# The second routing in two chains of four tiles, the first chunk's products in order of arrival, and one subtraction on GpSimd

## What was changed

There are three parts. In the first chunk of the folding, the products are put in the order in which the pieces of the two matrices arrive. The subtraction that yields the low part of the second low-rank matrix (`b2_lo`) moves from VectorE to GpSimd, where it stands ahead of the additions of the bias, and the first addition of the bias now comes after the last gating; on VectorE three of the sums for tiles 4 to 7 (`c10_out`) come ahead of the first gating. The second routing becomes two chains of four tiles, with other operations of VectorE between their steps, and TensorE works on the rows of the first four tiles between the two turns.

```diff
--- before.py
+++ after.py
@@ -279,12 +279,16 @@
                 pool.wait_ge(x_lo_done, g + 1)
                 nc.gpsimd.tensor_tensor(a01, a01, s_kept[:, S2, g], ALU.subtract).then_inc(s_summed, 1)
 
+            pool.wait_ge(b2_hi_done, 1)
+            pool.wait_ge(c10_done, 1)
+            nc.gpsimd.tensor_tensor(b2_lo[:, :], b2_f[:, :], b2_hi[:, :].bitcast(F32),
+                                    ALU.subtract).then_inc(b2_lo_done, 1)
+            pool.wait_ge(hg_done, 4)
             pool.wait_ge(bias_in, 16)
             pool.wait_ge(left_added, 2)
             nc.gpsimd.tensor_tensor(sums[:, 0:HALF_T, RIGHT:], sums[:, 0:HALF_T, RIGHT:],
                                     bias_all[:, RIGHT:].unsqueeze(1).to_broadcast([P, HALF_T, LEFT_OUT]),
                                     ALU.add).then_inc(bias_added, 1)
-            pool.wait_ge(hg_done, 4)
             for t in range(HALF_T, TILES):
                 pool.wait_ge(c11_done, t - HALF_T + 1)
                 pool.wait_ge(left_added, t // PER_SECOND + 1)
@@ -403,8 +407,9 @@
             nc.scalar.copy(sums[:, 0:HALF_T, 0:RIGHT],
                            bias_all[:, 0:RIGHT].unsqueeze(1).to_broadcast([P, HALF_T, RIGHT])).then_inc(bias_put, 1)
             hgt_high(0, 1)
-            exp(3, 0, TILES)
+            exp(3, 0, HALF_T)
             hgt_high(1, 0)
+            exp(4, HALF_T, TILES)
             hgt_high(1, 1)
 
         @block.vector
@@ -624,12 +629,10 @@
             weigh(1, 0, HALF_T)
             s_split_low(S4)
             gate(0, HALF_T)
-            dve.wait_ge(b2_hi_done, 1)
-            nc.vector.tensor_tensor(b2_lo[:, :], b2_f[:, :], b2_hi[:, :].bitcast(F32),
-                                    ALU.subtract).then_inc(b2_lo_done, 1)
+            for t in range(HALF_T - 1):
+                c10_out(t)
             gated(0, 0, H1)
-            for t in range(HALF_T):
-                c10_out(t)
+            c10_out(HALF_T - 1)
             dve.wait_ge(c10_done, HALF_T)
             first_logits(HALF_T, TILES)
             settle()
@@ -643,30 +646,35 @@
             gated(0, 1, H1)
             c11_out(0)
             h2_out(0)
+            left_out(0)
             hgt_low(0, 1)
-            c11_out(1)
-            c11_out(2)
             h2_out(1)
-            left_out(0)
-            left_out(1)
-            c11_out(3)
             logits2 = found[:, :, LOGITS2:LOGITS2 + E]
             dve.wait_ge(h2_added, 2)
             maxima(logits2, 0, HALF_T)
+            c11_out(1)
+            compare(logits2, 0, HALF_T)
+            left_out(1)
+            count_equal(0, HALF_T)
+            c11_out(2)
+            choose(0, HALF_T)
+            weigh(3, 0, HALF_T)
+            c11_out(3)
+            gate(0, HALF_T)
+            gated(1, 0, H2)
             h2_out(2)
             h2_out(3)
             dve.wait_ge(h2_added, TILES // PER_SECOND)
             maxima(logits2, HALF_T, TILES)
-            compare(logits2, 0, TILES)
-            count_equal(0, TILES)
-            choose(0, TILES)
-            weigh(3, 0, TILES)
-            gate(0, TILES)
-            gated(1, 0, H2)
+            compare(logits2, HALF_T, TILES)
+            left_out(2)
+            count_equal(HALF_T, TILES)
+            hgt_low(1, 0)
+            choose(HALF_T, TILES)
+            weigh(4, HALF_T, TILES)
+            left_out(3)
+            gate(HALF_T, TILES)
             gated(1, 1, H2)
-            left_out(2)
-            left_out(3)
-            hgt_low(1, 0)
             hgt_low(1, 1)
 
             def tile_out(t):
@@ -721,16 +729,25 @@
 
             passes = ((False, False), (False, True), (True, False))
 
-            for h in range(2):
-                pe.wait_ge(m_hi_done, 1 + h)
-                for b in range(KC):
-                    if h == 0:
-                        pe.wait_ge(s_hi_done, 1 + b * P // S0_CUT)
-                    folding(b, 0, False, False, True, False, (h,))
-            for h in range(2):
-                pe.wait_ge(m_lo_done, 1 + h)
-                for b in range(KC):
-                    folding(b, 0, False, True, False, False, (h,))
+            here, later = range(S0_CUT // P), range(S0_CUT // P, KC)
+            pe.wait_ge(m_hi_done, 1)
+            pe.wait_ge(s_hi_done, 1)
+            for b in here:
+                folding(b, 0, False, False, True, False, (0,))
+            pe.wait_ge(m_lo_done, 1)
+            for b in here:
+                folding(b, 0, False, True, False, False, (0,))
+            pe.wait_ge(s_hi_done, 2)
+            for b in later:
+                folding(b, 0, False, False, True, False, (0,))
+            pe.wait_ge(m_hi_done, 2)
+            for b in range(KC):
+                folding(b, 0, False, False, True, False, (1,))
+            for b in later:
+                folding(b, 0, False, True, False, False, (0,))
+            pe.wait_ge(m_lo_done, 2)
+            for b in range(KC):
+                folding(b, 0, False, True, False, False, (1,))
             for b in range(KC):
                 pe.wait_ge(s_lo_done, 1 + b * P // S0_CUT)
                 folding(b, 0, True, False, False, False)
@@ -877,19 +894,26 @@
             p3(1)
             p3(2)
             p3(3)
-            for t in range(HALF_T):
-                from_hg1(t, False, False)
+            from_hg1(0, False, False)
+            from_hg1(1, False, False)
             turn(1, 0)
-            turn(1, 1)
+            from_hg1(2, False, False)
+            from_hg1(3, False, False)
             pe.wait_ge(h2_added, TILES // PER_SECOND)
             pe.wait_ge(left_added, 3)
             from_hg1(4, True, False)
+            pe.wait_ge(b2_lo_done, 1)
+            pe.wait_ge(hgt_lo_done, 3)
+            from_hg2(0, False, True).then_inc(lora_summed, 1)
+            from_hg2(1, False, True).then_inc(lora_summed, 1)
+            turn(1, 1)
+            from_hg2(2, False, True).then_inc(lora_summed, 1)
+            from_hg2(3, False, True).then_inc(lora_summed, 1)
             pe.wait_ge(left_added, 4)
             from_hg1(5, True, False)
-            pe.wait_ge(b2_lo_done, 1)
-            for t in range(HALF_T + 2):
-                pe.wait_ge(hgt_lo_done, 3 + t // PER_TURN)
-                from_hg2(t, False, True).then_inc(lora_summed, 1)
+            pe.wait_ge(hgt_lo_done, 4)
+            from_hg2(4, False, True).then_inc(lora_summed, 1)
+            from_hg2(5, False, True).then_inc(lora_summed, 1)
             from_hg2(6, True, False)
             from_hg1(6, False, True).then_inc(lora_summed, 1)
             for h, (a, b) in enumerate(LAST_HALVES):
```

## The computation

```python
def cond(x, ids, W, Wr, A, B):                 # first layer
    base = jnp.einsum('btd,od->bto', x, W)
    logits = jnp.einsum('btd,ed->bte', x, Wr) + 5.0 * one_hot(ids, 8)[:, None, :]
    topw, topi = jax.lax.top_k(logits, 2)
    gates = jnp.sum(one_hot(topi, 8) * softmax(topw)[..., None], axis=-2)
    h = jnp.einsum('btd,erd->bter', x, A)
    return base + 2.0 * jnp.einsum('bter,bte,eor->bto', h, gates, B)

def ffn(x, W_base, b_base, W_router, lora_A, lora_B):   # second layer
    probs = softmax(xf @ W_router.T)
    topk_p, topk_i = jax.lax.top_k(probs, 2)
    topk_p = topk_p / jnp.sum(topk_p, axis=-1, keepdims=True)
    w = jnp.sum(one_hot(topk_i, 8) * topk_p[..., None], axis=1)
    h = jnp.einsum('td,erd->ter', xf, lora_A)
    lora_out = jnp.einsum('ter,eor,te->to', h, lora_B, w) * 2.0
    return x @ W_base.T + b_base + lora_out

return x + ffn(cond(x, ids, ...), ...)         # x is (8, 128, 512) f32
```

## Baseline

| | before |
|---|---|
| median of 3 runs | 72.5 us (72.38 to 72.78) |
| profiled execution | 72.73 us, span 70.9 us |
| TensorE busy | 67.3 us (95%) |
| VectorE busy | 57.6 us (81%) |
| ScalarE busy | 29.5 us (42%) |
| GpSimd busy | 21.4 us (30%) |
| chain that ended last | TensorE 54%, VectorE 35%, issue 6% |

### Its profile

One profiled execution on the slowest core, in us unless ns is written; L12 is line 12 of the kernel. 1 busy time (PEld: TensorE's weight loads), 2 busy tenths in 40 slices (PEclk: granted clock), 3 DMA queues, 4 the chain that ended last, 5 costly groups with the idle time before them and its releaser, 6 DMA issues.

```text
span 70.9 us, 1146 instructions
## 1 busy us (share of the span) xinstructions
PE 67.3 (95%) x414; PEld 65.2 (92%) x414; DVE 57.6 (81%) x136; ACT 29.5 (42%) x54; POOL 21.4 (30%) x20
## 2 busy tenths in 40 slices
PE   5999999999999999999999999999999999999950
PEld 5989999999999999999999999999899996888940
DVE  1075899936589999999999999998699989779760
ACT  0640356407992458998998500191300102400000
POOL 4000000399999997000000000000005100998000
PEclk9999999999999999999999999999999999999997
DMA  0889999996000000000000000000000000009974
GB/s 0 254 311 327 391 408 401 414 369 241 19 0 0 0 0 0 0 9 0 5 0 0 0 0 0 0 0 0 0 0 9 0 0 0 0 5 363 373 274 173
DMA packets 3989, 7.71 MB, mean 109 GB/s; under 512 B 528, under 2 KB 1808, under 8 KB 3984
## 3 DMA queue, kind: packets, MB, share of 16 engines
q1 hardware_dynamic: 3696, 7.31, 27.6%
q10 hardware_dynamic: 288, 0.33, 1.3%
HBM read 5.54 MB, written 2.10 MB: 108 GB/s over the span
## 4 chain that ended last, share of the span: by engine, by line
PE 54%; DVE 35%; issue 6%; ACT 1%; DVEq 0%
PE ps L716 26%; PE ps L795 11%; PE ps L766 9%; DVE wm_lo L477 5%; PE ps L693 4%; PE ps L790 3%; DVE found L506 3%; DVE turn_f L571 2%; DVE found L500 2%; DVE t_lo L482 2%; DVE x_f L511 2%; DVE top L520 2%; DVE x_lo L579 2%; DVE x_lo L441 2%; DVE found L587 1%
## 5 line engine op out<-in xcount | busy, mean ns | idle before, releaser
L284 POOL TENSOR_TENSOR x_f<-x_f,bias_all 128x480 f32<-128x480 f32 x1 | 1.2, 1227 | 25.9 <-DVE x_f L593 25.9
L766 PE MATMUL ps<-t_hi,wm_hi 128*128 128x392 f32 x24 | 8.3, 345 | 0.0
L766 PE MATMUL ps<-t_lo,wm_hi 128*128 128x392 f32 x24 | 8.2, 341 | 0.0
L766 PE MATMUL ps<-t_hi,wm_lo 128*128 128x392 f32 x24 | 8.2, 341 | 0.0
L274 POOL TENSOR_TENSOR wm_f<-x_f 128x512 f32<-128x512 f32 x2 | 3.7, 1852 | 12.0 <-DMA x_f<-xt 12.0
L716 PE MATMUL ps<-wm_hi 128*128 128x256 f32 (+1 forms) x32 | 6.7, 335 | 0.0
L291 POOL TENSOR_TENSOR x_f<-x_f,bias_all 128x512 f32<-128x512 f32 x4 | 5.1, 1302 | 5.1 <-DVE x_f L593 5.1
L716 PE MATMUL ps<-wm_lo,wm_hi 128*128 128x256 f32 (+1 forms) x32 | 5.9, 311 | 0.0
L716 PE MATMUL ps<-wm_hi,wm_lo 128*128 128x256 f32 (+1 forms) x32 | 5.8, 309 | 0.0
L716 PEld LDWEIGHTS ps<-wm_hi 128*128 128x128 f32 x32 | 5.6, 205 | 0.3 <-ACT wm_hi L300 0.3
L674 DVE TENSOR_TENSOR x_f<-ps,x_f 128x512 f32<-128x512 f32 x7 | 4.7, 690 | 1.2 <-PE ps L795 1.1
(11 more groups left out here) (112 smaller groups left out, 184.0 us busy)
## 6 DMA issues: line engine op xcount, KB each, us to landing
x_f<-xt SPq DMA_DIRECT2D x4, 512.0 KB, 9.6
out<-x_f SPq DMA_DIRECT2D x7, 256.0 KB, 2.0
wm_f<-wm SPq DMA_DIRECT2D x3, 580.0 KB, 6.7
c_f<-ar SPq DMA_DIRECT2D x1, 272.0 KB, 10.3
wm_f<-s SPq DMA_DIRECT2D x2, 128.0 KB, 3.0
turn_f<-s_late SPq DMA_DIRECT2D x1, 256.0 KB, 7.8
bias_all<-bias SPq DMA_DIRECT2D x1, 256.0 KB, 10.7
b_f<-b SPq DMA_DIRECT2D x1, 256.0 KB, 10.3
```

The source lines that it names most:

```text
L766: mm = nc.tensor.matmul(ps[:, bank, 0:SIDE], left(low_x, t, c), right(low_r, c), start=(clears and c == 0 and n == 0), stop=(c == 1 and n ...
```

## On the chip

Run time went up by 1.9%.

The changed kernel took 73.88 us (median of 4 runs, 73.42 to 74.31) against 72.48 us (72.38 to 72.78): ratio 1.0191, interval 1.0149 to 1.0233, or about 1.4 us slower. The profiled execution took 74.04 us with a span of 72.2 us.

What follows compares the result with a forecast made beforehand. TensorE was taken to bound the kernel. The chains' 2.3 us delay less 1.9 us of moved work gave 0.4 us lost, earlier gains included; rounded down for what interleaving hides: 72.8 us, range 72.1 to 73.4.

Steps and rivals of the forecast that it cites:

- the wait of TensorE at the last turn: Second routing: TensorE, its moved work done, stands idle nearly 1 us, against 0.41 for VectorE before the first turn now.
- the net loss of the two chains: Second routing: second gating some 2.3 us later, less 1.9 us of moved TensorE work, 0.4 us lost, earlier gains included.
- The low part on GpSimd: Ahead of the first routing's second half: VectorE loses about 0.6 us of work; TensorE gains about 0.3, VectorE keeps about that.
- TensorE's 0.29 us wait at the first routing's second turn: At 49.85 us in the kernel before: this wait goes when the low part moves to GpSimd.
- The end: Last row additions on VectorE: they bunch but stay just behind TensorE; no size was given.
- The first chunk: Folding, products ordered by arrival: TensorE may leave the first chunk about 0.4 us earlier; 0.1 us was booked.
- the late block's bank: TensorE's late block needs a bank freed by VectorE's subtraction, done at 19.00 us; it starts at 19.12 already.
- The other way out: Second routing: interleaving hides latencies better, second gating near 61 us, no wait, 72.0 us; faster by over 0.5% had 0.26.

## Review

### Why the prediction was wrong

The prediction forecast 72.8 us, 0.3 more than before, and at most 73.4; measured were 73.88, 1.4 more. It had the direction right, and the wait of TensorE at the last turn. Two steps failed: the net loss of the two chains was put at 0.4 us and TensorE ended 0.84 later, and the stores behind the last row addition were not in the sum and cost 0.42.

**The main cause** is the split of the second routing. With that part alone put back to one chain of eight tiles, and the other two kept, the kernel took 0.9974 of the time before (0.9938 to 1.0009). With the split alone on the old kernel the trace grew by 1.3 us from the first routing's first gate row to the end; with the whole change it grew by 1.2. Two chains of four cost VectorE more than one of eight, since a step costs nearly as much with half the tiles: in the kernel before, the last four steps ahead of a gating took 0.88 us with four tiles (48.22 to 49.10) and 1.01 with eight (57.45 to 58.46). Two row additions, a low part and a 0.46 us wait for ScalarE also lie ahead of the last gating now. It ended at 62.53 us instead of 59.75, and TensorE waited 1.13 us for it.

**The chains: right in kind, too small.** The prediction set the last gating at 62.0, some 2.3 us later, against 1.9 us of products moved ahead of the last turn, and called the loss 0.4. Measured: 2.78 later; 2.78 − 1.92 = 0.86, and TensorE ended 0.84 later (68.29 to 69.13). Of each, 0.14 us had come before the first routing's first gate row (42.43 against 42.29), so behind it TensorE lost 0.70. The forecast wait of nearly 1 us was there with 1.13, in part by luck: TensorE too came to it later, at 61.45 where the forecast makes it about 61.0. In the first chain it waited 0.38 us for a sum of the interleaved order, which was not foreseen; the first turn started only behind that, and VectorE's 0.46 us wait was for this turn's high part. With that low part later in VectorE's order and one row addition behind the last gating, this gating came 0.75 us earlier; no run took away the 0.38 us wait alone.

**The low part on GpSimd: a gain that was put too high.** The prediction took 0.6 us off VectorE and let it keep 0.3, with 0.3 for TensorE. VectorE got 0.16: from the gate row to the next logits 3.32 us became 3.16, since the gating beside GpSimd's subtraction took 1.12 us instead of 0.68. TensorE's 0.29 us wait at the first routing's second turn, which was to go, was still 0.24. Against the 0.3 this would explain about 0.15 of the 0.5 us by which the last gating came later than forecast; the rest is not divided by any run. Started later, the subtraction let the gating be (0.68) and held a step of the first routing's second chain for 0.81 us instead of 0.19; the time did not fall (1.0187). The Trainium skill, "SBUF — State Buffer", section "Who interferes with whom", says that a VectorE instruction with two inputs in SBUF contends with a GpSimd instruction that reads SBUF, and that the one that starts second is blocked until the first is done. The traces agree: what was held had both inputs in SBUF; two short steps ended within 0.05 us behind GpSimd's row and the gating 0.55 us behind it, while sums with one input in PSUM ran at their usual 0.5 us beside it.

**The end: the step that was not in the sum.** The prediction saw the last row additions bunch, and said that they stay just behind TensorE. They did (0.50 us behind, 0.46 before). But it stopped there: the first row addition, behind the last low part in VectorE's order, came at 64.51 instead of 62.43, so the same stores had 2 us less, ran at about 400 GB/s from 66 to 71 us, and the stretch from the last addition to the end grew from 2.15 to 2.57 us. With GpSimd's first addition of the bias early and two row additions put ahead of that low part, this stretch was 2.17 us, against 2.62 with GpSimd's addition early alone. The pieces of the trace are 0.84 for TensorE, 0.04 for the last addition and 0.42 for the stores, together 1.30, as 72.2 − 70.9.

**The first chunk: small as booked, for another reason.** Of an estimated 0.4 us, 0.1 was booked; none arrived. The stop was nearer than the one named: not the late block's bank, but the second chunk, for which TensorE waited 0.36 us.

**The other way out**, a second gating near 61 us, did not occur. With less work ahead of it the last gating came 0.75 us earlier and the kernel took 1.0077 of the time before (1.0039 to 1.0115): less lost, not faster.

### What to carry to other kernels

When a chain of short dependent steps is split to feed another engine sooner, follow the last link: TensorE's end moved with the last gating less the work moved in front of it, here 2.78 − 1.92 us. It follows only as far as the next wait: when that gating came 0.75 us earlier, TensorE's end came 0.28 earlier, as it then waited 0.81 us for the first turn's low part. Carry the sum to the last store: row additions that stood behind a wait in VectorE's order began 2.1 us later and left the stores crowded, 0.42 us at the end. And a row moved to GpSimd was not free for VectorE, whose steps with both inputs in SBUF were held beside it (1.12 us instead of 0.68). An engine named last in the chain of waits need not be the one that costs the time: GpSimd's additions ended 0.8 us earlier in one run, and the last row addition still ended 0.46 us behind TensorE, against 0.50.

### What the hardware showed unexpectedly

A VectorE operation of 128x32 elements, 0.18 or 0.19 us by itself, took 0.81 us beside a 1.29 us subtraction on GpSimd and 0.91 us beside a 1.22 us addition, and ended 0.04 and 0.05 us after GpSimd's row did. So the hold was what was left of GpSimd's row when the operation started (0.77 and 0.86 us) and had little to do with the operation's own length. Four MAX8, with one input each, ran in their usual 0.37 us together in the same stretch as the subtraction.
